# x's first part ahead of w, shared copies in tile 0, early transposes, and the last tile's stores split by rows

**Profile.** One profiled execution on the slowest core, in us unless ns is written; L12 is line 12 of the kernel. 1 busy time (PEld: TensorE's weight loads), 2 busy tenths in 40 slices (PEclk: granted clock), 3 DMA queues, 4 the chain that ended last, 5 costly groups with the idle time before them and its releaser, 6 DMA issues.

```text
span 211.7 us, 5493 instructions
## 1 busy us (share of the span) xinstructions
PE 175.9 (83%) x2256; PEld 128.0 (60%) x2256; DVE 106.5 (50%) x171; ACT 81.4 (38%) x90; POOL 2.9 (1%) x14
## 2 busy tenths in 40 slices
PE   0069896999999999999999999999999999766000
PEld 0069685867777677767776777767776777311000
DVE  0038979574666466645665556655665466100000
ACT  1100000034553455335633473337333734499400
POOL 5000000000000000000000000000000000000000
PEclk9999999699999999999999999999999999999755
DMA  5999999999999999999999999999999998689992
GB/s 221 391 384 411 427 433 430 409 434 433 394 391 393 433 423 429 430 429 424 424 433 429 439 416 431 434 427 426 424 435 424 429 433 340 261 348 435 432 410 122
DMA packets 7544, 85.06 MB, mean 402 GB/s; under 512 B 1006, under 2 KB 1007, under 8 KB 3436
## 3 DMA queue, kind: packets, MB, share of 16 engines
q1 hardware_dynamic: 3728, 42.84, 48.7%
q10 hardware_dynamic: 3804, 42.05, 47.1%
HBM read 43.09 MB, written 41.79 MB: 401 GB/s over the span
## 4 chain that ended last, share of the span: by engine, by line
PE 77%; ACT 6%; DMA 5%; issue 4%; DVE 2%; ACTq 0%; SPq 0%; DVEq 0%
PE work_ps L299 40%; PE work_ps L306 18%; PE logit_ps L325 17%; ACT y_sb L187 5%; DMA x_sb<-in_r_x_dram 5%; DVE turned L244 1%; PE work_ps L314 1%; DVE w_cols L254 1%; ACT h_sb L200 0%; SPq L134 0%; ACTq L176 0%; DVEq L243 0%; ACTq L225 0%; DVE quarters L250 0%; ACTq L199 0%
## 5 line engine op out<-in xcount | busy, mean ns | idle before, releaser
L244 DVE COPY turned<-work_ps 128x512 f32<-128x512 f32 x160 | 99.9, 683 | 73.4 <-PE work_ps L299 73.4
L299 PEld LDWEIGHTS work_ps<-ident,x_sb 128*128 128x128 f32 x640 | 80.8, 196 | 40.7 <-issue 34.5
L299 PE MATMUL work_ps<-ident,x_sb 128*128 128x128 f32 x640 | 92.3, 295 | 14.3 <-DMA x_sb<-in_r_x_dram 12.2
L187 ACT ACTIVATE y_sb<-logit_ps 128x1024 f32<-128x1024 f32 x74 | 72.1, 1030 | 77.1 <-PE logit_ps L325 77.1
L325 PE MATMUL logit_ps<-w_cols,h_sb 32*128 32x512 f32 x296 | 42.2, 639 | 3.1 <-ACT y_sb L187 3.1
L306 PE MATMUL work_ps<-turned,w_sb 128*32 128x128 f32 x1280 | 43.7, 278 | 0.5 <-ACT h_sb L200 0.5
L306 PEld LDWEIGHTS work_ps<-turned,w_sb 128*32 128x32 f32 x1280 | 32.8, 110 | 9.9 <-ACT h_sb L200 5.3
L325 PEld LDWEIGHTS logit_ps<-w_cols,h_sb 32*128 32x128 f32 x296 | 11.6, 182 | 11.9 <-issue 6.8
L200 ACT ACTIVATE h_sb<-work_ps,bias 128x128 f32<-128x128 f32 x8 | 2.9, 367 | 35.2 <-PE work_ps L314 35.2
L187 ACT ACTIVATE y_sb<-work_ps 128x1024 f32<-128x1024 f32 x6 | 6.0, 1089 | 0.0
L325 PE MATMUL work_ps<-w_cols,h_sb 32*128 32x512 f32 x24 | 3.4, 638 | 1.8 <-ACT y_sb L187 1.3
(11 more groups left out here) (6 smaller groups left out, 0.8 us busy)
## 6 DMA issues: line engine op xcount, KB each, us to landing
x_sb<-in_r_x_dram SPq DMA_DIRECT2D x16, 2048.0 KB, 17.3
out_dram<-y_sb ACTq DMA_DIRECT2D x16, 2048.0 KB, 17.7
x_sb<-in_r_x_dram SPq DMA_DIRECT2D x8, 1005.0 KB, 18.3
out_dram<-y_sb ACTq DMA_DIRECT2D x8, 1005.0 KB, 18.9
w_sb<-in_L_rec_w_dram SPq DMA_DIRECT2D x1, 1024.0 KB, 5.3
w_sb<-in_L_rec_w_dram ACTq DMA_DIRECT2D x1, 224.0 KB
bias<-in_L_rec_b_dram ACTq DMA_DIRECT2D x4, 0.1 KB, 12.5
w_sb<-in_L_rec_w_dram ACTq DMA_DIRECT2D x1, 26.0 KB
```

What stands on the lines that cost most here:

```text
L187: nc.scalar.activation(cols[:, e * per:(e + 1) * per, :], logits[:, e * per * BANK:(e + 1) * per * BANK].rearrange("p (g v) -> p g v", v=B ...
L244: nc.vector.tensor_copy(turned[:, slot, :], bank[:, :]).then_inc(round_copied, 1)
L299: ins = nc.tensor.transpose(bank[:, j * P:(j + 1) * P], blocks[:, m, :], ident[:, :])
```

**Starting point.**

| | before |
|---|---|
| time, median of 3 (lowest to highest) | 211.7 us (211.39 to 211.8) |
| the profiled execution, its own time | 213.5 us |
| its span | 211.7 us |
| PE busy | 175.9 us (83%) |
| DVE busy | 106.5 us (50%) |
| ACT busy | 81.4 us (38%) |
| moved by DMA | 85.06 MB, mean 402 GB/s |
| mean granted TensorE clock | 0.96 |

**Reference program.**

```python
x = r_x            # 1024 x 10202, float32
h = sigmoid(x @ w + b)      # w: 10202 x 32, b: 32
y = sigmoid(h @ w.T)        # 1024 x 10202, float32
```

**Modification.** SyncE issues x's first part of tile 0 ahead of w, and w's three end loads go from ScalarE's queue to SyncE's, behind the x loads of tile 0. In tile 0 ScalarE copies the odd rounds to SBUF and VectorE the even ones, with a semaphore each; `wait_copied` picks the one to wait for. The turning of w's chunks 2 and 3 moves from tile 1 to tile 0. TensorE does 20 transposes of the identity before its first real one. Each store of the last tile is issued as three: 112, 14 and 2 rows.

```diff
+    EARLY = ROUNDS // 2
+    WARM = 20
...
+        def early(t):
+            return isinstance(t, int) and t == 0
+        def copies_done(t, r):
+            return r // 2 + 1 if early(t) else ROUNDS * t + r + 1 - EARLY
...
-            for to, rows in w_loads:
-                sp.dma_start(to, rows).then_inc(w_loaded, 16)
             for t in range(2):
                 for c in range(0, CHUNKS, 2):
                     load(t, t, c)
+                    if (t, c) == (0, 0):
+                        for to, rows in w_loads:
+                            sp.dma_start(to, rows).then_inc(w_loaded, 16)
+                if t == 0:
+                    sp.wait_ge(w_padded, 1)
+                    for to, rows in w_end_loads:
+                        sp.dma_start(to, rows).then_inc(w_end_loaded, 16)
...
+                    if isinstance(t, int) and t == TILES - 1:
+                        for rows in (slice(0, 112), slice(112, 126), slice(126, P)):
+                            act.dma_start(y_tiles[t, rows, cols], out[rows, :]).then_inc(done, 16)
+                    else:
+                        act.dma_start(y_tiles[t, :, cols], out).then_inc(done, 16)
+            def copy_round(r):
+                act.wait_ge(round_turned, r + 1)
+                if r >= TURNED:
+                    act.wait_ge(round_summed, r + 1 - TURNED)
+                nc.scalar.copy(turned[:, r % TURNED, :], turn_ps[r % TURN_BANKS][:, :]).then_inc(round_copied_act, 1)
...
-            act.wait_ge(w_padded, 1)
-            for to, rows in w_end_loads:
-                act.dma_start(to, rows).then_inc(w_end_loaded, 16)
...
+            for r in range(1, ROUNDS, 2):
+                copy_round(r)
...
-            for r in range(ROUNDS):
+            for r in range(0, ROUNDS, 2):
                 copy_round(0, 0, r, r >= TURNED)
-                if r == 3 * CHUNK_ROUNDS - 1:
+                if r == 2 * CHUNK_ROUNDS - 2:
                     dve.wait_ge(w_loaded, 16 * len(w_loads))
                     w_columns(0, 2)
+                if r == 4 * CHUNK_ROUNDS - 2:
+                    w_columns(2, 4)
             for r in range(ROUNDS):
                 copy_round(1, 1, r, True)
                 if r == CHUNK_ROUNDS - 1:
                     copy_quarters(0, True)
-                    w_columns(2, 4)
...
+            def wait_copied(t, r):
+                if early(t) and r % 2:
+                    pe.wait_ge(round_copied_act, r // 2 + 1)
+                else:
+                    pe.wait_ge(round_copied, copies_done(t, r))
...
+            for _ in range(WARM):
+                nc.tensor.transpose(turn_ps[0][:, 0:P], ident[:, :], ident[:, :])
```

More of the change, by code:

```diff
@@ L89, in rec_autoencoder @@
         round_copied = sem("round_copied")
+        round_copied_act = sem("round_copied_act")
         round_summed = sem("round_summed")
@@ L142, in _ @@
                 for c in range(0, CHUNKS, 2):
-                    sp.wait_ge(stored[parity * CHUNKS + c], 16 * TILES // 2)
+                    sp.wait_ge(stored[parity * CHUNKS + c],
+                               16 * (TILES // 2 + (2 if parity == (TILES - 1) % 2 else 0)))
         @block.gpsimd
@@ L175, in store @@
                     act.wait_ge(probs_ready, EVACS * (CHUNKS * t + c + 1))
-                    act.dma_start(y_tiles[t, :, cols], part_of(y_sb, parity, c)[:, 0:cols.stop - cols.start]
-                                  ).then_inc(stored[parity * CHUNKS + c - c % 2], 16)
+                    out = part_of(y_sb, parity, c)[:, 0:cols.stop - cols.start]
+                    done = stored[parity * CHUNKS + c - c % 2]
+                    if isinstance(t, int) and t == TILES - 1:
[8 more added lines that the diff above has]
+                nc.scalar.copy(turned[:, r % TURNED, :], turn_ps[r % TURN_BANKS][:, :]).then_inc(round_copied_act, 1)
             def probs(t, parity, c, uses, logits=logit_ps):
@@ L293, in turn @@
                     if r >= TURN_BANKS:
-                        pe.wait_ge(round_copied, ROUNDS * t + r + 1 - TURN_BANKS)
+                        wait_copied(t, r - TURN_BANKS)
                     elif started and r < 2:
-                        pe.wait_ge(round_copied, ROUNDS * t + r - 1)
+                        wait_copied(t - 1, ROUNDS + r - 2)
+                    elif started:
+                        wait_copied(t - 1, ROUNDS - TURN_BANKS)
                     for j in range(ROUND):
@@ L303, in add @@
                 for r in range(c * CHUNK_ROUNDS, (c + 1) * CHUNK_ROUNDS):
-                    pe.wait_ge(round_copied, ROUNDS * t + r + 1)
+                    wait_copied(t, r)
                     for j in range(ROUND):
@@ L369, in _ @@
             add_quarters(TILES - 1)
-            pe.wait_ge(round_copied, ROUNDS * TILES)
+            wait_copied(TILES - 1, ROUNDS - 1)
             pe.wait_ge(h_ready, TILES)
```

**After the run.** The kernel now needs 2.6% more time.

| | before | changed |
|---|---|---|
| time, median of 6 (lowest to highest) | 211.75 us (211.39 to 212.54) | 217.94 us (216.02 to 218.64) |
| ratio, 95% interval | | 1.0263 (1.0231 to 1.0294) |
| the profiled execution, its own time | 213.5 us | 217.78 us |
| its span | 211.7 us | 216.0 us |

The changed kernel is slower, by 6.2 us. The profiled execution of before was itself 1.8 us above its median, so an ordinary span of before is about 210 us, not 211.7 us: twelve of thirteen further executions had spans of 209.8 to 210.3 us.

The account below looks back on a forecast made before the run. DMA engines, full nearly throughout, were taken to bound the kernel, with one or two lagging engines setting the end. 211.7 less 2.0 us (idle time) less 1.5 us (split stores) gave about 208.2 us, range 205.8 to 210.8 us.

Parts of the forecast that it names:

- The start: Kernel start and tile 1: the early changes together bring TensorE to its steady pace 4 to 6 us sooner.
- x ahead of w: Kernel start: with x no longer behind 1 MB of w, the first transpose comes near 9 us, before 12.2.
- a quicker first 32 transposes: Tile 0: a warm engine and two copying engines take some 1.7 us off the first 32 transposes' 6.08 us.
- a wait in tile 1 gone: Tile 1: moving the column turn away saves 1.22 us of waiting and probably the slow stretch behind it.
- a wait for x's second part: Tile 0: x's second part comes no earlier, so part of both early gains becomes waiting; no size given.
- The idle time near the end: DMA engines near the end: an earlier TensorE returns 3.4 us as a mean over 16 engines, counted as 2 us.
- a lagging engine: One or two DMA engines set the end; having idled less in the gap, they are counted to regain 2 us.
- way to the slower side: Last stores: lagging engines have no idle time and get the small stores' extra rows; 213.2 us, slower 0.05.
- The tail: Kernel end: from 208 us the DMA share is 0.12, lasting to nearly 211 us, set by one or two engines.
- The split of the last stores: Last tile: split stores take three rows, 40 KB, from two engines, counted as the lagging two; 1.5 us gained.
- Theory R: Last tile, follow-up theory, not in the forecast: row ranges make engines read the same few partitions, stretching packets; no chance given.

**Why the prediction was wrong.**

**The start.** The prediction had TensorE reach its steady pace 4 to 6 us sooner, by x ahead of w, a quicker first 32 transposes and a wait in tile 1 gone. It did so 4.1 us sooner (first decode at 38.59 us, before 42.69 us). The first transpose came at 9.14 us, predicted was near 9 us; 1.9 us came off the first 32, predicted 1.7 us; and as foreseen a part went into a wait for x's second part, 3.07 us. Behind that wait the granted clock also fell, to 0.64 from 18 to 20 us and 0.51 from 20 to 22 us, which cost 1.4 us (2.73 less 2.21 us, and 1.94 less 1.08 us) and which the prediction hadn't counted. The changes at the start were measured together only.

**The idle time near the end, counted as 2 us of gain.** The idle time went, as said: the DMA share from 178 to 182 us rose from 0.34 to 1.01. But it gave nothing at the end. With the early start kept and the last stores whole, the kernel took 212.03 us against 211.82 us (ratio 1.0003, 0.9989 to 1.0016). Sixteen DMA engines share the bytes, and in the profiled executions most did finish about three microseconds sooner, near 204.4 us in place of 207.8 us (part of that can be the long execution of before, told below); one went on until 209.3 us, at 24 GB/s and a share of 0.06. The step that failed is that a lagging engine would have idled 2 us in the gap. An ordinary execution of before ends near 210 us of span, too, so this engine got nothing back. The packet records of before agree: from 178 to 190 us no moment is without a packet in flight, and for 1.7 us in all just one was, so one engine worked on while fifteen were idle. That it is the one that ends last is argued from its never being idle. The prediction had this as half of its way to the slower side, lagging engines with no idle time to give back, and that half came true. Which engine it is, and why it has more to do, the runs don't show. The page of the profile lists 9 packets of instruction fetching at 0.3% of 16 engines' span, which is 0.003 x 16 x 210, or 10 us of one engine's time (the nine records add up to 8.7 us); if they all fell on one engine, that would suffice, but no run shows it.

The tail was misread as well: the profiled execution of before, at 213.5 us, was 1.8 us above its median, and its nearly 3 us behind 208 us were taken for those of every execution.

**The split of the last stores, counted as 1.5 us of gain.** This is the step that decided the outcome, and it had the wrong sign. The prediction treated a store of fewer rows as the same work dealt to fewer engines: each row one packet at about 27 GB/s, wherever it lies. One packet a row is in the records (16384 or 8040 bytes), and 16384 bytes in 618 ns are 27 GB/s for whole stores; in the changed kernel they took 808 ns. How the rows are dealt to engines was its estimate; the 48 packets of 4 bytes more fit it, and no record names an engine. Its way to the slower side, too, knew only a second row on an engine, 1.5 us. Measured: with only the split made, on the kernel before, the time went to 218.41 us (ratio 1.0305), 6.6 us more; with only the split taken out of the changed kernel it fell from 217.94 to 212.03 us.

**The main cause.** The last tile's stores, once they take ranges of rows in place of all 128, slow the DMA engines themselves. In the changed kernel a 16384-byte packet that began after 191.75 us took 808 ns on average and up to 3247 ns, in place of 618 ns, and from 195 to 205 us engines with a share of 0.97 and 0.98 moved 296 and 317 GB/s. The 255 such packets lost 48 us of engine time, 3.0 us for each of 16, and the shorter ones 0.6 us more; the last engine to finish lost more than that mean, as the engines also end further apart: from 208 to 209 us their share was still 0.44, against 0.08 with whole stores. It isn't the number of stores: nine stores cut by columns, each over all 128 partitions, took 212.80 us. Small stores that leave engines out don't explain it: 96, 16 and 16 rows, by the count of packets over sixteen engines each, took 218.44 us. It isn't ScalarE, whose sigmoids waited 2.38 and 3.80 us behind its issues: with the small stores on SyncE's queue it was free 7.1 us sooner, and the time was still 217.19 us. And 112 rows alone, with the rest unstored, took 214.14 us, 2.1 us more than whole stores with 0.65 MB less to store.

Why the packets stretch isn't shown. Theory R, that several engines read from the same few partitions at once, was the author's guess. The order of the measured means (618 ns for whole stores, 767, 808 and 883 ns with 112 rows, with 112, 14 and 2, and with 96, 16 and 16) and the cut by columns (469 ns for 0.75 of the bytes) don't speak against it, but no run here shows which engine reads which partition. A rival stands beside it: a range of partitions is here always a range of y's rows in HBM as well, so it may be the writing side that slows, and no run separates the two.

**What to carry to other kernels.**

Don't trim or rebalance large stores by rows while the DMA engines are full: keep all 128 partitions in each, and if a store has to be cut, cut it by columns (0.8 us for six more stores here, where the cut by rows cost 6 us). That was measured for stores alone, with 112, 14 and 2 rows, with 96, 16 and 16, and with 112 alone. Where the DMA engines are full from end to end, an earlier start of the compute engines was worth here what the last DMA engine to finish was idle, not what the mean of sixteen was (212.03 us against 211.82 us, though the mean share from 178 to 182 us rose from 0.34 to 1.03); look at the share in the last windows, where 0.06 is one engine. And read GB/s beside the share: a share of 0.97 with the rate down to 296 GB/s meant stretched packets here, and issuing earlier, with the small stores on SyncE's queue, didn't mend them (217.19 us).

**What the runs showed of the hardware that was not expected.**

- A store of 112 rows, as large as it is, stretched packets without any small store in flight: 767 ns on average and up to 3732 ns, in place of 618 ns.
- An issue on a DMA queue is not always short. Ordinary stores took 0.34 us each with several in flight (0.353 us at most for the last nine of the run with whole stores); once row ranges were in flight single issues took up to 3.47 us, SyncE's own queue among them (six issues in 11.2 us, median 1.65 us), and in the cut by columns the median was 1.18 us, at most 1.30 us. What holds an issue stays open.
- Behind a wait of 3.07 us in tile 0 came a stretch at a lower granted clock: 0.51 from 20 to 22 us and 0.80 on average from 20 to 25 us, and 32 sums took 1.94 us in place of 1.08 us, 1.8 times as long. The wait alone doesn't explain it: in the cut by columns and with 112 rows alone TensorE waited 3.03 and 3.09 us at the same place, the granted clock was 1.00 from 17 to 25 us, the same work took 2.21 and 1.08 us, and the first decode came at 37.25 and 37.36 us. What sets it off, the runs don't show. The 20 early transposes did take over the slow stretch at the start: by the trace of before most of the first 32 real ones start 0.21 us apart, and later ones 0.11 us; in the changed kernel the steps of 0.21 us fall on the early ones, and the first 32 real ones come 0.11 us apart where none waits. The granted clock stands at 1.00 in all these stretches (before from 12 to 18 us, in the changed kernel from 4 to 13.5 us), so the slow one shows in the starts alone. In four of the six kernels with early transposes the clock fell behind the wait all the same.
